# A one-core Perceiver kernel: VectorE's masked minimum, context splits, loads and the tail's shares in another order

## The chip, the cores and the metric

One NeuronCore of a Trainium2 chip runs one launch. The metric is the device time of the launch in microseconds, the median of several runs. Engines: TensorE (PE; PEld is its weight load), VectorE (DVE), ScalarE (ACT), GpSimd (POOL) and SyncE (SP), whose queue here issues nearly all DMAs.

## The reference

64 query rows of 512 attend to a context of 6272 rows, with 32 query heads over 8 key/value heads of 128, rotary positions and an additive mask; then come a block with a masked 512x512 weight and a block that mixes four streams with a matrix made doubly stochastic by 50 Sinkhorn rounds.

```python
x = x + xattn(layernorm(x), ctx, ctx, mask, wq, wk, wv, wo)
#   q = rope(x @ wq), k = rope(ctx @ wk), v = ctx @ wv
#   out = softmax(q k^T / sqrt(128) + mask) v, then out @ wo
x = x + gelu(layernorm(x) @ ((w1 @ w2.T) * sparse_mask) + b2)
x = x + mix(layernorm(x))      # H_res = sinkhorn_log(logits, 50 rounds, tau 0.1)
#   u = -logsumexp(Z + v), v = -logsumexp(Z + u), 50 times; H_res = exp(Z + u + v)
```

## The kernel before

**Blocks, units, slots.** The context is worked on in seven blocks (`b`) of 896 rows, each of seven tiles of 128 rows. A block has four units (`g`, `UNITS`) of two key/value heads; a slot (`s`) is one head, `h` counts heads over all blocks. Blocks 1 to 5 are called `middle`, block 0 `first` or `start`, block 6 `last`. Every float32 operand of a matmul is held as a high and a low part, and each product is three matmuls (`split_matmul`, lines 625 to 627).

**A slot.** TensorE computes the scores of a head in two halves (`pe_scores`, `i` 0 and 1) into one pair of banks `p_s`. VectorE's `mask_scores` (L1370) adds the mask, writes the negated scores to SBUF and folds their minimum into the running one `n_run`. ScalarE's `act_exp` takes the exponential and its sums and makes the high plane (`act_plane`), VectorE the low plane (`plane_low`, L1354); both planes are transposed by DMA (`turn_probs`) and scaled to `pt_hi` and `pt_lo` by ScalarE (`act_pt`); then TensorE multiplies them with the values (`pe_pv`). The second half of the scores may only be written once `mask_scores` of the first is done. `acc_scale` (L1394) and `acc_add` (L1399), together `sums()`, rescale a head's accumulator by factors that SyncE's queue spreads over the partitions (`row_of_factors`, `spread_factors`) and add the product; the next head's `pe_pv` waits for the add, the next `spread_factors` for the scale. `keep_sums` (L1382) folds in the sums of the exponentials. Keys of the next unit are projected in four pieces (`pe_project_k`); VectorE's `k_rope` (L1339 to L1341) and GpSimd's `rotate` (L1214 to L1219) apply the rotary positions and split them. Values are projected in pieces (`values`), split by ScalarE (L953) and VectorE (L1347).

**The next block's context.** `load_ctx` fetches a tile into one of four buffers `ctx_raw` (tile `t` takes buffer `t % 4`), so tile 4 can be fetched once tile 0 is split by ScalarE (`ctx_hi`, L1022) and VectorE (`ctx_lo`, L1308), tile 5 after tile 1, tile 6 after tile 2. TensorE's first key piece of a block needs tiles 0 to 3, the second needs all seven. `load_rope` fetches the cosine and sine tables (2 x 448 KB), which the next block's first `k_rope` needs.

**Order of the work.** It is written out by hand, in program order, for each engine: `pe_slot`, `act_slot`, `dve_slot`, `pool_unit`, and `sp_block` for the queue. Each instruction waits for counting semaphores; what stands behind a waiting one on the same engine waits too.

**The tail.** The output projection runs over 32 heads with a weight in nine parts (`WO_FIRST`: heads 0, 4, 7, 11, 15, 18, 22, 25, 29). `act_wo_hi(i)` makes the high part, `wo_low(i)` the low one, on GpSimd (L1245) for 0, 1 and 2, on VectorE (L1428) for the others; `acc_normalise`, `act_acc_hi` and `acc_low` (L1440) do the same for the accumulators, two heads' groups at a time. TensorE stops after head 17 for the last `pe_pv`. The Sinkhorn rounds are a chain of 98 scans on 64x4x8 elements: a step is `sink_scan` (L1653), then `sink_quotients`, a copy (L1658) and a reciprocal (L1659) that read the scan's result `sx` and write different columns of `sq`, which the next scan reads. Behind it VectorE and ScalarE both branch on a flag that says whether the long form is needed; with these inputs it is not.

Of the kernel before, what the change touches and what calls it, by code (L numbers as in the profile page):

```python
# [24 lines left out]
TOK = 64  # L25
# [25 lines left out]
SPREAD_FLOOR = 80.0  # L51
assert NB * BK == KEYS and UNITS == 4
# [104 lines left out]
def perceiver(nc, A):  # L157
    with ExitStack() as ctx:
# [255 lines left out]
        kz_ready = sem("kz_ready")  # L414
        inv_spread = sem("inv_spread")
        acc_normal = sem("acc_normal")


# [40 lines left out]
        def _(sp):  # L459
# [67 lines left out]
            for h in range(HKV):  # L527
                if h + 3 < HKV:
                    for r in range(3):
                        load_stage(3 * (h + 3) + r)  # L530
                if h == HKV - 1:
                    load_mask(1)
                turn_probs(h, 0)
                if h == HKV - 2:
                    load_rope(1)
                turn_probs(h, 1)
                row_of_factors(h)
                spread_factors(h)
                if h == HKV - 3:
                    for t in range(4):  # L540
                        load_ctx(sp, 1, t)
                if h == HKV - 2:
                    for t in range(4, KT):
                        load_ctx(sp, 1, t)

            def sp_block(b):

                for h in range(HKV):
                    if h == HKV - 1:
                        load_mask(b + 1)  # L550
                    if h == HKV - 2:
                        load_ctx(sp, b + 1, 4)
                    turn_probs(HKV * b + h, 0)
                    if h == HKV - 2:
                        load_rope(b + 1)
                        load_ctx(sp, b + 1, 5)
                    turn_probs(HKV * b + h, 1)
                    row_of_factors(HKV * b + h)
                    if h < 2:
                        for t in range(2 * h, 2 * h + 2):  # L560
                            load_ctx(sp, b + 1, t)
                    if h == HKV - 2:
                        load_ctx(sp, b + 1, 6)
                    spread_factors(HKV * b + h)
# [443 lines left out]
        def _(act):  # L1008
# [32 lines left out]
            def act_slot(b, g, s, prev=True, last=False):  # L1041
# [23 lines left out]
                if s == 0 and g == UNITS - 1:  # L1065
                    if start:
                        values(0)
                    elif not last:
                        split_ctx(2, 3)
                    act_exp(act, b, g, s, 1)  # L1070
                    act_plane(act, b, g, s, 1)
                    if last:
                        act_wo_hi(act, 2)
                        act_pt(act, h, 0)
                    elif start:
                        values(1)
                        split_ctx(0, 1)
                        values(2)
                        split_ctx(2, 3)
                        act_pt(act, h, 0)  # L1080
                        values(3)
                        split_ctx(4)
                        values(4)
                        split_ctx(5)
                        values(5, 6)
                    else:
                        act_pt(act, h, 0)
                        values(0, 1)
                        split_ctx(4, 5)
                        values(2)  # L1090
# [14 lines left out]
                else:  # L1105
# [4 lines left out]
                    if middle and g == UNITS - 2:  # L1110
                        values(3)
                        split_ctx(0, 1)
# [23 lines left out]
            act_wo_hi(act, 7)  # L1136
            act_acc_hi(act, 3)
            act_wo_hi(act, 8)
# [29 lines left out]

            act.wait_ge(dve_step, DVE_FLAG)
# [18 lines left out]
        def _(pool):  # L1188
# [58 lines left out]
            def pool_unit(b, g):  # L1247
# [7 lines left out]
                if b == NB - 1 and g == 2:  # L1255
                    wo_low(0)
                elif b == NB - 1 and g == 3:
                    for i in (2, 1):
                        wo_low(i)
# [21 lines left out]
        def _(dve):  # L1281
# [161 lines left out]
            def dve_slot(b, g, s, prev=True, last=False):  # L1443
# [25 lines left out]
                def sums():  # L1469
                    acc_scale(h - 1, ph)  # L1470
                    acc_add(h - 1, ph)
# [3 lines left out]
                if s == 0:  # L1475
                    if middle and g == UNITS - 1:
                        split_ctx(0)
# [34 lines left out]
                    else:  # L1512
                        split_ctx(1, 2)
                        plane_low(b, g, s, 1)
                        keep_sums(h, g, s)
                        sums()
                        values(0)
                        split_ctx(3)
                        values(1)
                        split_ctx(4, 5)  # L1520
# [14 lines left out]
                else:  # L1535
# [17 lines left out]
                    sums()  # L1553
                    if not last:
                        keep_sums(h, g, s)
# [15 lines left out]
            wo_low(4)  # L1571
# [3 lines left out]
            wo_low(6)  # L1575
# [79 lines left out]
            def sink_quotients():  # L1655
                def to_rows(n):
                    return sx[:, n:n + NS - 1, 7].unsqueeze(1).to_broadcast([TOK, NS, NS - 1])
                nc.vector.tensor_copy(sq[:, :, 2:7:2], to_rows(1)).then_inc(sk_linear, 1)  # L1658
                nc.vector.reciprocal(sq[:, :, 1:7:2], to_rows(0)).then_inc(sk_linear, 1)  # L1659
# [15 lines left out]
            sink_quotients()  # L1675
# [9 lines left out]
            sink_quotients()  # L1685
# [6 lines left out]
            for n in range(2, 2 * SINK - 1):  # L1692
                dve.wait_ge(sk_linear, 3 * n)
                sink_scan(n % 2)
                dve.wait_ge(sk_linear, 3 * n + 1)
                if n < 2 * SINK - 2:
                    sink_quotients()
            done = 6 * SINK - 5
# [91 lines left out]
```

## Time and profile before

| what | us |
|---|---|
| median of 3 runs (lowest, highest) | 996.85 (996.51, 999.02) |
| the profiled execution | 997.14 |
| its span | 995.4 |
| TensorE matmul busy | 912.1 (92%) |
| VectorE busy | 743.0 (75%) |
| ScalarE busy | 564.6 (57%) |
| GpSimd busy | 433.9 (44%) |

The span is what the trace covers; 1.7 us lie around it. Matmuls are pipelined, so their busy times overlap. In a timeline row the columns are start, length, engine, line, operation, output and inputs, and in brackets the idle time before it with what ended it. A blocked instruction that has been issued counts as busy. A row of waits gives the total, the number of times and the longest.

### The profile page before, as it was taken

What the parts mean: (1) busy time and instruction counts of PE and PEld (TensorE: products, weight loads), DVE (VectorE), ACT (ScalarE), POOL (GpSimd) and SP (SyncE); (2) the same over time, 40 slices, a digit from 0 to 9 for tenths busy, and PEclk for the clock granted to TensorE, in tenths of its full rate; (3) what the DMA queues carried; (4) which work ended last, traced back from release to release, by engine and by line L of the source; (5) the groups of instructions that cost most, each with busy time, mean ns of one, the idle gap of its engine ahead of it and who ended that gap; (6) DMA issues with size and microseconds to landing.
All of it is one profiled execution on the core that took longest, in us unless ns stands there. A gap on an engine that the chain in (4) does not pass through costs nothing.

```text
span 995.4 us, 15171 instructions
## 1 busy us (share of the span) xinstructions
PE 912.1 (92%) x5057; PEld 806.0 (81%) x5057; DVE 743.0 (75%) x1452; ACT 564.6 (57%) x881; POOL 433.9 (44%) x373
## 2 busy tenths in 40 slices
PE   6999999999999999999999999999999999998500
PEld 5999998889888888888888888888888888866300
DVE  6466776777786778877787776878778678766787
ACT  2365555656666666666666565766666665674200
POOL 3674560455443455544445454255543357530000
PEclk9999999999999999999999999999999999999655
DMA  9578665564465545656565545566437568692000
GB/s 277 133 141 183 133 90 113 109 117 67 68 155 89 97 81 93 126 105 92 71 134 95 104 81 85 117 104 112 77 67 148 109 127 151 122 242 81 1 0 6
DMA packets 272733, 107.03 MB, mean 108 GB/s; under 512 B 219280, under 2 KB 264080, under 8 KB 272656
## 3 DMA queue, kind: packets, MB, share of 16 engines
q1 hardware_dynamic: 270544, 105.01, 55.1%
q10 hardware_dynamic: 2112, 1.05, 0.4%
q8 instruction: 41, 0.67, 0.3%
q14 instruction: 36, 0.29, 0.2%
HBM read 54.45 MB, written 0.19 MB: 55 GB/s over the span
## 4 chain that ended last, share of the span: by engine, by line
PE 72%; DVE 11%; DMA 6%; issue 3%; ACT 3%; SPq 3%; POOL 2%; DVEq 0%; ACTq 0%; POOLq 0%
PE p_kv L625 15%; PE p_kv L626 15%; PE p_kv L627 15%; PE p_o L627 4%; PE p_o L626 4%; PE p_o L625 4%; PE p_s L627 4%; PE p_s L625 4%; PE p_s L626 4%; DMA ctx_raw<-in_ctxT 3%; DVE sx L1653 2%; PE p_f L697 2%; SPq L487 2%; DVE sq L1658 2%; DVE sq L1659 1%
## 5 line engine op out<-in xcount | busy, mean ns | idle before, releaser
L1214 POOL TENSOR_TENSOR rc<-rc,rs 128x512 f32<-128x512 f32 x112 | 161.7, 1444 | 382.0 <-DVE rs L1341 382.0
L1354 DVE SCALAR_TENSOR_TENSOR planes<-scores,planes 128x896 f16<-128x896 f32 x112 | 132.6, 1183 | 69.1 <-ACT planes L980 68.0
L625 PE MATMUL p_kv<-ct_hi,wk_hi 128*128 128x384 f32 (+1 forms) x440 | 160.9, 366 | 5.5 <-DVE ct_lo L1308 4.2
L625 PE MATMUL p_kv<-wv_hi,ct_hi 128*128 128x512 f32 (+1 forms) x448 | 163.4, 365 | 0.7 <-POOL wv_lo L1196 0.7
L626 PE MATMUL p_kv<-wv_lo,ct_hi 128*128 128x512 f32 (+1 forms) x448 | 163.3, 365 | 0.0
L627 PE MATMUL p_kv<-wv_hi,ct_lo 128*128 128x512 f32 (+1 forms) x448 | 162.3, 362 | 0.0
L627 PE MATMUL p_kv<-ct_hi,wk_lo 128*128 128x384 f32 (+1 forms) x440 | 159.6, 363 | 0.0
L626 PE MATMUL p_kv<-ct_lo,wk_hi 128*128 128x384 f32 (+1 forms) x440 | 159.5, 363 | 0.0
L1370 DVE CUSTOM_DVE_ANT_0 scores<-p_s,mask_sb,n_run 128x896 f32<-128x896 f32 x112 | 128.3, 1146 | 40.5 <-PE p_s L627 39.6
L963 ACT ACTIVATE pt_hi<-turned 128x896 fp32r<-128x896 f16 x112 | 105.8, 945 | 65.4 <-PE p_o L627 45.9
L1219 POOL TENSOR_TENSOR kt_lo<-rc,kt_hi 128x512 fp32r<-128x512 f32 x112 | 133.4, 1191 | 9.0
L973 ACT ACTIVATE scores<-scores,n_run 128x896 f32<-128x896 f32 x112 | 115.4, 1031 | 0.0
L625 PE MATMUL p_o<-pt_hi,v_parts 128*128 128x256 f32 x392 | 111.3, 284 | 0.0
L627 PE MATMUL p_o<-pt_hi,v_parts 128*128 128x256 f32 x392 | 110.9, 283 | 0.0
L626 PE MATMUL p_o<-pt_lo,v_parts 128*128 128x256 f32 x392 | 110.7, 282 | 0.0
L980 ACT ACTIVATE planes<-scores 128x896 f16<-128x896 f32 x112 | 106.6, 952 | 3.5
L963 ACT ACTIVATE pt_lo<-turned 128x896 fp32r<-128x896 f16 x112 | 105.3, 940 | 4.7 <-DMA turned<-planes 4.5
L953 ACT ACTIVATE v_parts<-p_kv 128x512 fp32r<-128x512 f32 x100 | 57.9, 585 | 87.5 <-PE p_kv L627 47.1
L1339 DVE TENSOR_TENSOR rc<-p_kv,cos_sb 128x512 f32<-128x512 f32 x112 | 69.3, 618 | 39.5 <-PE p_kv L627 38.7
L1217 POOL CAST kt_hi<-rc 128x512 fp32r<-128x512 f32 x112 | 94.5, 843 | 7.2
L1347 DVE TENSOR_TENSOR v_parts<-p_kv,v_parts 128x512 fp32r<-128x512 f32 x100 | 67.7, 677 | 37.5 <-ACT v_parts L953 37.0
L627 PEld LDWEIGHTS p_kv<-wv_hi,ct_lo 128*128 128x128 f32 x448 | 84.6, 189 | 13.8
(195 smaller groups left out, 1758.6 us busy)
## 6 DMA issues: line engine op xcount, KB each, us to landing
ctx_raw<-in_ctxT SPq DMA_DIRECT2D x42, 256.0 KB, 5.9
stage<-in_wq SPq DMA_DIRECT2D x16, 512.0 KB, 7.3
fac_all<-fac_row SPq DMA_DIRECT2D x55, 128.0 KB, 4.2
turned<-planes SPq DMA_TRANSPOSE x224, 3.0
cos_sb<-in_cosT SPq DMA_DIRECT2D x7, 448.0 KB, 4.0
sin_sb<-in_sinT SPq DMA_DIRECT2D x7, 448.0 KB, 4.7
mask_sb<-in_mask SPq DMA_DIRECT2D x14, 224.0 KB, 3.6
stage<-in_wk SPq DMA_DIRECT2D x4, 512.0 KB, 6.1
```

The lines of the kernel that those rows point to most:

```text
L625: nc.tensor.matmul(out, w_hi, x_hi, start=start, stop=False)
L626: nc.tensor.matmul(out, w_hi, x_lo, start=False, stop=False)
L627: return nc.tensor.matmul(out, w_lo, x_hi, start=False, stop=stop)
L963: nc.scalar.activation(dst[:, :, q], turned[:, i, plane, :, :], ACT.Copy, scale=1.0 / LIFT).then_inc(ready, 1)
L973: nc.scalar.activation(scores[:, i, :], scores[:, i, :], ACT.Exp, bias=n_run[:, b % 2, c], scale=-1.0, accum_out=rsum[:, c]).then_inc(prob ...
L980: nc.scalar.activation(planes[:, i, 0, :], scores[:, i, :], ACT.Copy, scale=LIFT).then_inc(plane_hi_ready, 1)
L1214: nc.gpsimd.tensor_tensor(rc[:, i // 2, f], rc[:, i // 2, f], rs[:, i // 2, f], ALU.add).then_inc(k_rotated, 1)
L1217: nc.gpsimd.tensor_copy(kt_hi[:, i // 2, f], rc[:, i // 2, f]).then_inc(k_hi_ready, 1)
L1219: nc.gpsimd.tensor_tensor(kt_lo[:, i // 2, f], rc[:, i // 2, f], kt_hi[:, i // 2, f].bitcast(F32), ALU.subtract).then_inc(k_lo_ready, 1)
L1339: nc.vector.tensor_tensor(rc[:, i // 2, f], src[:, 0:n], cos_sb[:, f], ALU.mult)
L1354: nc.vector.scalar_tensor_tensor(out=planes[:, i, 1, :], in0=scores[:, i, :], scalar=LIFT, in1=planes[:, i, 0, :], op0=ALU.mult, op1=ALU.s ...
L1370: nc.vector.tensor_tensor_reduce(out=scores[:, i, :], in0=p_s[:, :, :].rearrange("p f n -> p (f n)")[:, 0:BK], in1=mask_sb[:, :], scale=-1 ...
```

## The change

**Loads (`sp_block` and the first block).** In slot 6 of a middle block tiles 4 and 5 are both loaded ahead of the first pair of transposes, tile 6 between the two pairs, and the tables behind both pairs, ahead of the factor row. In block 0 the tables move from between the pairs to behind the factor row, and tiles 4 to 6 ahead of them and of the spreading of the factors.

**Splits and sums in middle blocks.** ScalarE splits tile 2 at the end of unit 2 with tiles 0 and 1, and interleaves tiles 4 and 5 with the values. VectorE leaves `sums` and `keep_sums` out of the second slot of unit 2; the sums stand behind the first `mask_scores` of unit 3 (`sums(2)`), followed by the splits of tiles 0 and 1, and the keeping behind that slot's second `plane_low`. Tile 2 follows alone, tile 4 is drawn ahead of a value split.

**Output projection.** The low parts 4 and 6 of the weight go from VectorE to GpSimd, behind its parts 2 and 1. ScalarE's high part 8 stands ahead of the accumulators' last high part.

**Chain of scans.** From step 16 (`SHARED`) on the copy is made by ScalarE, 82 times, ahead of its read of the flag; the scan waits for it (`sums_copied`) and for its own engine. Steps before 16 stay on VectorE.

```diff
+SHARED = 16
...
+        sums_copied = sem("sums_copied")
...
+        def scaled(n):
+            return 3 * n if n <= SHARED else 3 * SHARED + 2 * (n - SHARED)
+        def sums_to_rows(n):
+            return sx[:, n:n + NS - 1, 7].unsqueeze(1).to_broadcast([TOK, NS, NS - 1])
...
                 turn_probs(h, 0)
-                if h == HKV - 2:
-                    load_rope(1)
                 turn_probs(h, 1)
                 row_of_factors(h)
+                if h == HKV - 2:
+                    for t in range(4, KT):
+                        load_ctx(sp, 1, t)
+                    load_rope(1)
                 spread_factors(h)
                 if h == HKV - 3:
                     for t in range(4):
-                        load_ctx(sp, 1, t)
-                if h == HKV - 2:
-                    for t in range(4, KT):
                         load_ctx(sp, 1, t)
...
                         load_mask(b + 1)
                     if h == HKV - 2:
                         load_ctx(sp, b + 1, 4)
+                        load_ctx(sp, b + 1, 5)
                     turn_probs(HKV * b + h, 0)
                     if h == HKV - 2:
+                        load_ctx(sp, b + 1, 6)
+                    turn_probs(HKV * b + h, 1)
+                    if h == HKV - 2:
                         load_rope(b + 1)
-                        load_ctx(sp, b + 1, 5)
-                    turn_probs(HKV * b + h, 1)
                     row_of_factors(HKV * b + h)
                     if h < 2:
                         for t in range(2 * h, 2 * h + 2):
                             load_ctx(sp, b + 1, t)
-                    if h == HKV - 2:
-                        load_ctx(sp, b + 1, 6)
                     spread_factors(HKV * b + h)
...
                     elif not last:
-                        split_ctx(2, 3)
+                        split_ctx(3)
                     act_exp(act, b, g, s, 1)
                     act_plane(act, b, g, s, 1)
...
                         act_pt(act, h, 0)
-                        values(0, 1)
-                        split_ctx(4, 5)
+                        values(0)
+                        split_ctx(4)
+                        values(1)
+                        split_ctx(5)
                         values(2)
...
                     if middle and g == UNITS - 2:
                         values(3)
-                        split_ctx(0, 1)
+                        split_ctx(0, 1, 2)
...
             act_wo_hi(act, 5)
             act_wo_hi(act, 6)
             act_wo_hi(act, 7)
+            act_wo_hi(act, 8)
             act_acc_hi(act, 3)
-            act_wo_hi(act, 8)
...
+            for n in range(SHARED, 2 * SINK - 2):
+                act.wait_ge(sk_linear, scaled(n) + 1)
+                nc.scalar.activation(sq[:, :, 2:7:2], sums_to_rows(1), ACT.Copy).then_inc(sums_copied, 1)
             act.wait_ge(dve_step, DVE_FLAG)
             again = act.value_load(wide_flag[0:1, 0:1])
...
                 elif b == NB - 1 and g == 3:
-                    for i in (2, 1):
+                    for i in (2, 1, 4, 6):
                         wo_low(i)
...
-                def sums():
-                    acc_scale(h - 1, ph)
-                    acc_add(h - 1, ph)
+                def sums(back=1):
+                    acc_scale(h - back, (ph + 1 - back) % HKV)
+                    acc_add(h - back, (ph + 1 - back) % HKV)
                 middle = 0 < b < NB - 1
                 mask_scores(b, g, s, 0)
                 if s == 0:
                     if middle and g == UNITS - 1:
-                        split_ctx(0)
+                        sums(2)
+                        split_ctx(0, 1)
                     if prev:
                         k_rope(b, g, 3)
                     plane_low(b, g, s, 0)
...
-                        split_ctx(1, 2)
+                        split_ctx(2)
                         plane_low(b, g, s, 1)
+                        keep_sums(h - 1, g - 1, 1)
                         keep_sums(h, g, s)
                         sums()
                         values(0)
-                        split_ctx(3)
+                        split_ctx(3, 4)
                         values(1)
-                        split_ctx(4, 5)
+                        split_ctx(5)
...
                     keys(2)
-                    sums()
-                    if not last:
-                        keep_sums(h, g, s)
+                    if not (middle and g == UNITS - 2):
+                        sums()
+                        if not last:
+                            keep_sums(h, g, s)
...
             acc_normalise(2)
             wo_low(3)
             acc_low(2)
-            wo_low(4)
             wo_low(5)
             acc_add(h, HKV - 1)
             acc_normalise(3)
-            wo_low(6)
             wo_low(7)
             acc_low(3)
             wo_low(8)
...
-            def sink_quotients():
-                def to_rows(n):
-                    return sx[:, n:n + NS - 1, 7].unsqueeze(1).to_broadcast([TOK, NS, NS - 1])
-                nc.vector.tensor_copy(sq[:, :, 2:7:2], to_rows(1)).then_inc(sk_linear, 1)
-                nc.vector.reciprocal(sq[:, :, 1:7:2], to_rows(0)).then_inc(sk_linear, 1)
+            def sink_place():
+                nc.vector.tensor_copy(sq[:, :, 2:7:2], sums_to_rows(1)).then_inc(sk_linear, 1)
+            def sink_invert():
+                nc.vector.reciprocal(sq[:, :, 1:7:2], sums_to_rows(0)).then_inc(sk_linear, 1)
...
-            sink_quotients()
+            sink_place()
+            sink_invert()
...
             for n in range(2, 2 * SINK - 1):
-                dve.wait_ge(sk_linear, 3 * n)
+                dve.wait_ge(sk_linear, scaled(n))
+                if n > SHARED:
+                    dve.wait_ge(sums_copied, n - SHARED)
                 sink_scan(n % 2)
-                dve.wait_ge(sk_linear, 3 * n + 1)
+                dve.wait_ge(sk_linear, scaled(n) + 1)
+                if n < SHARED:
+                    sink_place()
                 if n < 2 * SINK - 2:
-                    sink_quotients()
-            done = 6 * SINK - 5
+                    sink_invert()
+            done = scaled(2 * SINK - 2) + 1
```

## Rows read from the trace of the kernel before

**Rows 1.** Waits of TensorE: us in total, times, longest us

```profile
PE p_kv L625 <- DVE ct_lo L1308: 4.2, 4, 1.6
PE p_s L625 <- DVE n_run L1370: 3.4, 6, 0.6
...
PE p_kv L625 <- DVE v_parts L1347: 1.2, 1, 1.2
```

**Rows 2.** Timeline, TensorE, block 1, unit 3: start, us, instruction, idle before

```profile
267.89 0.33 PE L627 MATMUL p_s<-kt_hi,qt_lo 128*128 128x384 f32 x1
...
270.95 0.50 PE L625 MATMUL p_s<-kt_hi,qt_hi 128*128 128x512 f32 x1 [0.64 <-DVE n_run L1370]
```

**Rows 3.** Timeline, VectorE, the same stretch

```profile
268.10 0.43 DVE L1394 TENSOR_TENSOR acc<-acc,fac_all 128x256 f32<-128x256 f32 x1
268.63 0.42 DVE L1399 TENSOR_TENSOR acc<-acc,p_o 128x256 f32<-128x256 f32 x1
268.97 0.86 DVE L1382 SCALAR_TENSOR_TENSOR l_run<-l_run,fac,rsum 128x1 f32<-128x1 f32 x2
269.75 1.14 DVE L1370 CUSTOM_DVE_ANT_0 scores<-p_s,mask_sb,n_run 128x896 f32<-128x896 f32 x1
...
275.98 2.43 DVE L1308 TENSOR_TENSOR ct_lo<-ctx_raw,ct_hi 128x512 fp32r<-128x512 f32 x2
```

**Rows 4.** Timeline, SyncE's queue, end of block 0 and block 1

```profile
154.81 0.53 SPq L493 DMA_DIRECT2D fac_row<-fac  x1
...
159.11 0.94 SPq L454 DMA_DIRECT2D ctx_raw<-in_ctxT  x2
...
282.51 0.38 SPq L454 DMA_DIRECT2D ctx_raw<-in_ctxT  x1
```

**Rows 5.** DMA issues: KB each, median us from issue to landing

```profile
ctx_raw<-in_ctxT SPq DMA_DIRECT2D x42, 256.0 KB, 5.9
```

**Rows 6.** Timeline, VectorE, one step of the chain of scans

```profile
932.06 0.22 DVE L1653 TENSOR_TENSOR_SCAN sx<-sq,kz_col 64x32 f32<-64x32 f32 x1
932.31 0.17 DVE L1658 COPY sq<-sx 64x12 f32<-64x12 f32 x1
932.39 0.22 DVE L1659 RECIPROCAL sq<-sx 64x12 f32<-64x12 f32 x1
```

**Rows 7.** Busy time of L1653 by stretch: length, then busy us and count

```profile
939.65:987.48 47.83, 17.71 (x82) 0.50 0.00 0
```

**Rows 8.** Timeline, VectorE and ScalarE, ahead of the scans

```profile
927.02 0.13 DVE L1609 TENSOR_SCALAR mv<-mv 64x1 f32<-64x1 f32 x1
927.19 0.15 DVE L1612 TENSOR_SCALAR gg<-gg 64x1 f32<-64x1 f32 x1
...
928.60 0.17 DVE L1628 TENSOR_SCALAR sh<-sh 64x16 f32<-64x16 f32 x1
928.79 0.21 ACT L1147 ACTIVATE kk<-sh 64x16 f32<-64x16 f32 x1 [4.17 <-DVE sh L1628]
...
929.04 0.16 DVE L1671 TENSOR_REDUCE sx<-kk 64x4 f32<-64x16 f32 x1
```

**Rows 9.** Timeline, GpSimd and VectorE, around the output projection

```profile
884.29 3.43 POOL L1245 TENSOR_TENSOR wo_early_lo<-wo_early,wo_hi_v 128x1536 fp32r<-128x1536 f32 x1 [6.44 <-ACT wo_hi_v L997]
...
886.92 1.08 DVE L1394 TENSOR_TENSOR acc<-acc,fac_all 128x256 f32<-128x256 f32 x1 [1.69 <-DMA fac_all<-fac_row]
...
892.64 2.28 DVE L1428 TENSOR_TENSOR wo_ct_lo<-wo_ct,wo_hi_ct 128x2048 fp32r<-128x2048 f32 x1
...
899.52 2.29 DVE L1428 TENSOR_TENSOR wo_kt_lo<-wo_kt,wo_hi_qt 128x2048 fp32r<-128x2048 f32 x1 [1.39 <-ACT wo_hi_qt L997]
```

**Rows 10.** Timeline, TensorE, the same stretch

```profile
898.18 0.50 PE L872 MATMUL p_kv<-wo_hi_ct,acc 128*128 128x512 f32 x1 [0.89 <-DVE wo_ct_lo L1428]
...
905.35 0.50 PE L872 MATMUL p_kv<-wo_hi_qt,acc 128*128 128x512 f32 x1 [1.14 <-DVE wo_kt_lo L1428]
...
907.88 0.69 PE L872 MATMUL p_kv<-wo_hi_qt,acc 128*128 128x512 f32 x1 [1.34 <-DVE acc L1440]
```

More of the change, by code:

```diff
@@ L1692, in _ @@
             for n in range(2, 2 * SINK - 1):
-                dve.wait_ge(sk_linear, 3 * n)
+                dve.wait_ge(sk_linear, scaled(n))
+                if n > SHARED:
+                    dve.wait_ge(sums_copied, n - SHARED)
                 sink_scan(n % 2)
-                dve.wait_ge(sk_linear, 3 * n + 1)
+                dve.wait_ge(sk_linear, scaled(n) + 1)
+                if n < SHARED:
+                    sink_place()
                 if n < 2 * SINK - 2:
-                    sink_quotients()
-            done = 6 * SINK - 5
+                    sink_invert()
+            done = scaled(2 * SINK - 2) + 1
             nc.vector.reciprocal(uu[:, :], sx[:, :, 7]).then_inc(sk_linear, 1)
```

## The prediction

> **What bounds the kernel now.** I read the page's busy shares first, where TensorE leads by far, and its slices, nearly full until nine tenths of the span. Then I read who TensorE waits for [rows 1]. Inside the seven blocks its idle time is small and has three causes: 3.4 us for the masked minimum, 4.2 us for `ct_lo`, 1.2 us for `v_parts`. Everything else in the blocks hides under TensorE, so there a part of the change is worth only what it takes out of these rows. Behind the blocks comes a second stage, the output projection, where TensorE waits for weights split by VectorE, and a third, the chain of scans, where VectorE alone counts: 82 of its scans take 47.83 us [rows 7], 583 ns each. The profiled execution took 997.14 us, 0.29 us over the median of 996.85; I take differences against its trace and put them on the median.
>
> **Part 1, the minimum ahead of the sums (blocks 1 to 5, unit 3).** TensorE finishes the scores at 267.89+0.33 = 268.22. VectorE, however, first does the accumulator's scale and add and two keeps of the sums, from 268.10 to about 269.75, and only then the minimum [rows 2, 3]. TensorE, which needs that minimum before it overwrites the score banks, idles 0.64 us [rows 2]. The change starts the minimum at about 268.25, 1.5 us sooner; the wait of 0.64 goes entirely, since 1.5 is more. Next late is nothing: TensorE's own matmuls stand in line. Five blocks give 5 x 0.64 = 3.2 us, the rest of the 3.4 lies in the last block, which is not touched.
>
> Behind the minimum now stand scale and add (0.43+0.42 us), then two context splits in place of one, then the rotary products and the next minimum. A split takes 0.7 us, but up to 1.4 where GpSimd works beside it: two took 2.43 us at 275.98 [rows 3]. Scale, add and the second split, about 0.85+0.7 to 1.4, less the 1.5 us of the earlier start, put the second minimum between 0 and 0.8 us later than before; I take 0.55. The two keeps come further back and add 0.35. The planes, the transposes and the values behind them shift by as much. TensorE has the products with the values and three value projections (some 12 us) in front before it needs any of it, and I count at least 0.7 us of slack on each of tile 3's split, the first value split and the next minimum. Also held up: the spreading of the next factors, which waits for the scale, by 1.3 us; it is used some 10 us later. Cost 0, at worst 0.4 us a block (2.0 in all).
>
> **Part 2, splits and loads.** Tile 6 of the next block is the last to be loaded: its load goes out at 282.51, behind two pairs of transposes, the rotary tables and the factor row [rows 4]. A load takes 5.9 us to land [rows 5], then come both splits, and TensorE waits. With three tiles split sooner, tiles 4 and 5 are loaded ahead of the first transposes and tile 6 right after the third tile's split, at about 277.7. That is 4.8 us sooner, against stalls of at most 1.6 us (four of them, 4.2 us together [rows 1]), so the whole 4.2 goes. ScalarE splits a third tile ahead of the probabilities, which delays these by about 0.6 us; it idles after them in the old order, so part 1's slack covers it. The transposes are issued no later, since their planes are written after the waits that the loads add. The tables are now issued about 5 us later, at about 281.5, and land by about 287; they are needed at about 287. If they slip by 1 us, the first rotary product slips too, and TensorE still has another projection and the values' products to do.
>
> In the first block the loads stood behind the spreading of the factors: 159.11, while the factor row went at 154.81 [rows 4]. Now the tables no longer stand ahead of the second pair of transposes, and the loads go directly behind the factor row, at about 153.5: over 5 us sooner, and the 1.2 us for `v_parts` [rows 1] goes. The tables follow at 157, needed at 170: cost 0. Spreading the factors keeps its time, since it had waited for the row's landing.
> Blocks together: 3.2+4.2+1.2 = 8.6 us, between 5 and 8.6.
>
> **Part 3, the copy in the chain of scans.** A step is scan, copy, reciprocal: the copy starts 0.25 us after the scan, the reciprocal 0.08 after the copy (they overlap), the next scan 0.25 after that [rows 6]. From step 16 on, 82 copies move to ScalarE. On VectorE 0.08 us of the 0.583 go, leaving 0.50. Beside it runs scan, ScalarE's copy, scan. The nearest rows: an operation of VectorE starting at 928.60 (0.17 long) releases ScalarE at 928.79, 0.02 to 0.03 after its end; ScalarE's 64x16 exponential takes 0.21 and releases VectorE at 929.04, 0.04 after its end [rows 8]. So scan 0.22 + 0.03 + 0.20 to 0.21 + 0.04 = 0.49 to 0.50: a tie, ScalarE just in time. I take 0.501 to 0.502: 82 x 0.082 = 6.7 us. If ScalarE is 0.02 late, 82 x 0.062 = 5.1.
>
> The scan now has two waits, its own engine's and ScalarE's. L1612 has just this pair, its own engine's result fresh and ScalarE's long there, and starts 0.17 after L1609, which takes 0.13: a gap of 0.04, as with one wait [rows 8]. I take 0 for the second wait. The accumulator's add, which also has two waits, starts 0.10 after its scale's end, 268.10+0.43 to 268.63 [rows 3]; that is the upper bound, 0.07 a step. The Trainium skill ("Advanced Engine Details and Errata", Miscellaneous Facts) speaks against the change here: it puts the reading of a semaphore's value by a sequencer at 50 to 100 ns. By it the sum for part 3 would be anything from 2.7 us gained to 1.4 lost; the gap of 0.04 in rows 8 does not agree with it.
>
> On ScalarE the read of the flag and the branch now stand behind the 82 copies. VectorE still has a reciprocal, a scan and six small operations to do before ScalarE's final weights are wanted, by rows 6 over 1.5 us. Cost 0, at worst 1.
>
> **Part 4, two weight splits to GpSimd.** This takes 2 x 1.7 us from VectorE, and its waits cost TensorE 0.89, 1.14 and 1.34 us [rows 10]. I still take 0. A split of 1536 columns on GpSimd takes 3.43 us, and the two engines exclude each other: GpSimd's split ran 884.29 to 887.72, and VectorE's scale, 0.43 us elsewhere [rows 3], was issued at 886.92 and took 1.08, so it ended 0.28 after GpSimd did [rows 9]. So GpSimd's part 4 can only start when VectorE's part 3 lets go at 892.64+2.28 = 894.92, ends at 898.4, and TensorE starts it at 898.5, where it started at 898.18 [rows 10]. Part 6 waits for VectorE's part 5 (899.52+2.29 = 901.8 [rows 9]), ends at 905.2; TensorE started it at 905.35. VectorE's part 7 and the last accumulator splits, blocked until 905.2, end where they did, near 907.8, and the third wait stays at 907.88 [rows 10]. Bounds: if nothing excludes anything, TensorE gets part 6 about a microsecond sooner, VectorE 3.4 us, and together some 3 us are gained; if GpSimd gets in one operation later, 1.5 us are lost. Putting ScalarE's last split ahead of the last accumulator's costs nothing: VectorE is still busy.
>
> **Sum.** 8.6+6.7+0 = 15.3 us: 996.85-15.3 = 981.6 us.
>
> **The rivals.**
> - A, each scan pays for its two waits, or ScalarE's copy for its hops, 0.07 us a step more: part 3 is worth 6.7-5.7 = 1.0, total 987.3. For it the add's gap of 0.10; against it L1612.
> - B, the ends of blocks stay late: VectorE, which works through scale, splits and values without a break, becomes the one that TensorE waits for, 0.6 us a block: 981.6+3 = 984.6. For it the splits of 2.43 us; against it the slack of 0.7.
> - C, the exclusion doesn't bite in the tail: 978.6. Against it rows 9.
> - D, the change does not do what it says in the blocks: the stalls only move to the rotary tables or a later split, and of 8.6 us 1.5 remain: 988.7. Against it: TensorE ran a whole block-end without a `ct_lo` stall, since five ends gave four waits [rows 1].
> - E, slower: ScalarE's round in the scans sets the step. It decides against the kernel once it loses the 8.6 us that the blocks give: 8.6/82 = 0.105, so from 0.583+0.105 = 0.69 us a step, which would need hops of 0.13 each way where rows 8 show 0.03. At 0.75 the total is 996.85-8.6+82 x 0.167 = 1001.9.
>
> **How the numbers follow.** Forecast 0.58, A 0.14, B 0.12, C 0.06, D 0.07, E 0.03. Predicted is the forecast, 981.6. Its own bounds are 980.5 to 984. With A and B taken in, the range is 979.5 to 987.8; C, D and E are left out, 0.16 together. A measurement of this kernel tells 0.3% (3 us) from no change: faster 0.96, same 0.02, slower 0.02.
>
> **What would show it.** Right: no wait of TensorE for L1370 in unit 3 of blocks 1 to 5 and none for `ct_lo` or `v_parts`; scans from step 16 on at 0.50 us; in the tail waits of about 1.2, 0.9 and 1.3 us, with GpSimd's splits starting where VectorE's end. Wrong: scans at 0.55 or more (A), new waits of TensorE for values, tables or the minimum near the blocks' ends (B, D), GpSimd's splits running beside VectorE's (C). The prediction fails most easily on the tie of part 3, since 10 ns a step are 0.8 us.

## The result, and the profile after

The changed kernel took **982.44 us** (median of 4 runs, 981.44 to 983.41) against 996.68 for the kernel before: a ratio of **0.9853, 95% interval 0.9834 to 0.9871**. The forecast was 981.6 in a range of 979.5 to 987.8. The profiled execution took 982.13 us with a span of 980.3 us, 15.1 us shorter than the 995.4 of before. The head of its page (busy us, share of the span, instructions):

```profile
span 980.3 us, 15253 instructions
...
PE 908.8 (93%) x5057; PEld 806.3 (82%) x5057; DVE 733.1 (75%) x1368; ACT 579.7 (59%) x963; POOL 444.4 (45%) x375
...
PE 87%; DVE 5%; ACT 3%; issue 2%; POOL 1%; DMA 1%; SPq 0%; DVEq 0%; ACTq 0%; POOLq 0%
```

TensorE does the same work; 84 operations have left VectorE and 82 have come to ScalarE. In the chain that ended last (the last line) TensorE has 87% where it had 72%, and DMA 1% where it had 6%. Who TensorE waits for between 34 and 900 us (us in total, times, longest), to be read beside [rows 1] and [rows 10]:

```profile
PE p_s L821 <- DVE l_inv L1543: 2.0, 1, 2.0
PE p_kv L881 <- DVE acc L1454: 1.3, 1, 1.3
PE p_kv L881 <- POOL wo_kt_lo L1259: 0.8, 1, 0.8
PE p_s L634 <- DVE n_run L1384: 0.4, 1, 0.4
```

All waits for `ct_lo` and `v_parts` and five of the six for the minimum are gone; the 0.4 lies in the last block. To place the 15.1 us I cut both traces at the same five events:

| stretch, us | before | after | less |
|---|---|---|---|
| start to the first product of the values' projection (behind `wv_lo`) | 33.98 | 33.04 | 0.94 |
| from there to the product that waits for `l_inv`: the blocks | 850.59 | 839.27 | 11.32 |
| to the transposes of `xn`: the output projection | 32.92 | 31.20 | 1.72 |
| to the first scan of the loop | 13.99 | 13.64 | 0.35 |
| the loop of scans | 56.00 | 55.32 | 0.68 |
| to the end | 7.92 | 7.83 | 0.09 |

So the total was forecast well, but not its parts: the blocks gave 11.3 us instead of 8.6, the scans 0.7 instead of 6.7, and 3.1 us lie in stretches for which the sum had nothing. The start isn't touched by the change; its end lay between 32.2 and 34.0 us in all the profiles here, whatever the kernel.

**The scans.** A step of the changed kernel on VectorE and ScalarE, in steady state (start, length):

```profile
934.81 0.22 DVE L1674 RECIPROCAL sq<-sx 64x12 f32<-64x12 f32 x1
935.13 0.22 DVE L1668 TENSOR_TENSOR_SCAN sx<-sq,kz_col 64x32 f32<-64x32 f32 x1
935.38 0.22 DVE L1674 RECIPROCAL sq<-sx 64x12 f32<-64x12 f32 x1
...
934.81 0.22 ACT L1182 ACTIVATE sq<-sx 64x12 f32<-64x12 f32 x1 [0.35 <-DVE sx L1668]
935.38 0.22 ACT L1182 ACTIVATE sq<-sx 64x12 f32<-64x12 f32 x1 [0.35 <-DVE sx L1668]
```

ScalarE's copy starts together with the reciprocal, 0.03 after the scan's end, and ends with it, at 935.03. The hops (from VectorE's scan to ScalarE's copy and back) are as cheap as [rows 8] said. Yet the scan begins 0.10 after both, where [rows 6] show 0.03. The step is 0.570 instead of 0.50: rival A's number. Over the last 82 steps (length, then busy us and count of the scans):

```profile
925.45:972.47 47.02, 17.78 (x83) 0.50 0.00 0
```

That is 0.81 us less than the 47.83 of [rows 7].

**The output projection.** GpSimd's two added splits and VectorE's operations beside them:

```profile
881.49 4.54 POOL L1259 TENSOR_TENSOR wo_ct_lo<-wo_ct,wo_hi_ct 128x1536 fp32r<-128x1536 f32 x1 [6.04 <-ACT wo_hi_ct L1006]
888.64 4.25 POOL L1259 TENSOR_TENSOR wo_kt_lo<-wo_kt,wo_hi_qt 128x1536 fp32r<-128x1536 f32 x1 [2.61 <-ACT wo_hi_qt L1006]
...
880.37 2.28 DVE L1442 TENSOR_TENSOR wo_ct_lo<-wo_ct,wo_hi_ct 128x2048 fp32r<-128x2048 f32 x1
883.43 3.22 DVE L1454 TENSOR_TENSOR acc<-acc,acc 128x256 fp32r<-128x256 f32 x2 [0.78 <-ACT acc L1013]
887.23 2.29 DVE L1442 TENSOR_TENSOR wo_kt_lo<-wo_kt,wo_hi_qt 128x2048 fp32r<-128x2048 f32 x1 [0.57 <-ACT wo_hi_qt L1006]
...
891.51 3.53 DVE L1442 TENSOR_TENSOR wo_rope_lo<-wo_rope,wo_hi_wk 128x2048 fp32r<-128x2048 f32 x1
894.96 0.75 DVE L1454 TENSOR_TENSOR acc<-acc,acc 128x256 fp32r<-128x256 f32 x2
```

GpSimd's split at 881.49 is 4.54 long instead of 3.43 [rows 9]: VectorE's ends at 882.65, and 3.38 remain. In turn VectorE's two accumulator splits, 0.75 at 894.96, take 3.22 at 883.43 and end at 886.65, 0.62 after GpSimd has ended at 886.03. At 888.64 and 891.51 the same is seen again. These operations exclude each other, as the prediction had it.

### The profile page after: what moved, and what is told of

The parts are those of the page before. It is cut to its first block, busy times and chain, and to the rows that moved or that the text cites. A ratio compares the mean times of both kernels' runs of the same rounds, so it can differ in the third digit from the quotient of the medians.

```text
span 980.3 us, 15253 instructions
## 1 busy us (share of the span) xinstructions
PE 908.8 (93%) x5057; PEld 806.3 (82%) x5057; DVE 733.1 (75%) x1368; ACT 579.7 (59%) x963; POOL 444.4 (45%) x375
## 4 chain that ended last, share of the span: by engine, by line
PE 87%; DVE 5%; ACT 3%; issue 2%; POOL 1%; DMA 1%; SPq 0%; DVEq 0%; ACTq 0%; POOLq 0%
PE p_kv L634 18%; PE p_kv L635 18%; PE p_kv L636 18%; PE p_o L636 5%; PE p_o L635 5%; PE p_o L634 5%; PE p_s L636 4%; PE p_s L635 4%; PE p_s L634 4%; DVE sx L1668 2%; PE p_f L706 2%; ACT sq L1182 2%; DMA stage<-in_wk 1%; PE p_kv L881 1%; PE p_kv L882 1%
## 5 line engine op out<-in xcount | busy, mean ns | idle before, releaser
L1231 POOL CAST kt_hi<-rc 128x512 fp32r<-128x512 f32 x112 | 96.7, 863 | 7.2
L636 PEld LDWEIGHTS p_kv<-wv_hi,ct_lo 128*128 128x128 f32 x448 | 84.6, 189 | 13.8
```

Of the source, the lines that this page charges most:

```text
L636: return nc.tensor.matmul(out, w_lo, x_hi, start=False, stop=stop)
L1231: nc.gpsimd.tensor_copy(kt_hi[:, i // 2, f], rc[:, i // 2, f]).then_inc(k_hi_ready, 1)
```

## The experiments

**e1: the copies back on VectorE.** All else is as in the changed kernel.

```diff
-SHARED = 16
+SHARED = 2 * SINK - 2
```

> The changed kernel with all copies of the chain of scans back on VectorE. In the changed kernel's trace a step from 16 on takes 0.570 us (scan to reciprocal 0.25, reciprocal to scan 0.32) where it took 0.583. If that is all, part 3 is worth 82 x 0.013 = 1.1 us and this kernel takes about 983.5 us. If part 3 were worth the 6.7 us of the prediction, it would take 989.

Measured 984.21 us, ratio 0.9873 (0.9844 to 0.9902), against 0.9853; step 0.583. Part 3 is worth 1.8 us by the medians, which is inside the intervals of the two ratios, and 0.8 by the two traces' loops (56.13 and 55.32 us). The rest of the gain is elsewhere.

**e2: one semaphore.** ScalarE's copy raises the same semaphore as VectorE's reciprocal, so the scan needs a single wait for the same two results.

```diff
-            return 3 * n if n <= SHARED else 3 * SHARED + 2 * (n - SHARED)
+            return 3 * n
...
-                nc.scalar.activation(sq[:, :, 2:7:2], sums_to_rows(1), ACT.Copy).then_inc(sums_copied, 1)
+                nc.scalar.activation(sq[:, :, 2:7:2], sums_to_rows(1), ACT.Copy).then_inc(sk_linear, 1)
...
-                if n > SHARED:
-                    dve.wait_ge(sums_copied, n - SHARED)
```

> ScalarE's copy and VectorE's reciprocal count on one semaphore, so that the scan has one wait in place of two; order and engines as in the changed kernel. Theory W (the second wait costs 0.07 us a step): steps of 0.50 us, 82 x 0.07 = 5.7 us less, about 976.7. Theory H (the way from ScalarE back to VectorE costs it): steps stay at 0.57, about 982.4.

Measured 978.08 us, ratio 0.9804 (0.9769 to 0.9839). Its steps on VectorE:

```profile
934.91 0.22 DVE L1674 RECIPROCAL sq<-sx 64x12 f32<-64x12 f32 x1
935.17 0.22 DVE L1668 TENSOR_TENSOR_SCAN sx<-sq,kz_row 64x32 f32<-64x32 f32 x1
935.42 0.22 DVE L1674 RECIPROCAL sq<-sx 64x12 f32<-64x12 f32 x1
```

The gap ahead of the scan is 0.03 to 0.04 again, the step 0.507, the last 82 scans take 41.55 us. ScalarE's copy is the same in place and length. So it isn't the hops that cost 0.065 a step, it is the second wait.

**e3 and e6: a second wait that is met long ago.** The kernel before, with a wait on ScalarE's table added in each step, once behind the wait for VectorE's own result and once ahead of it.

```diff
                 dve.wait_ge(sk_linear, 3 * n)
+                dve.wait_ge(kz_ready, 1)
                 sink_scan(n % 2)
```

> The kernel before, with a second wait ahead of each scan from step 2 on, for a semaphore of ScalarE that has long been there; no copy is moved. Theory W: reciprocal to scan 0.32 in place of 0.25, 97 steps, 6.8 us more, about 1003.5. Theory H: 0.25, no change, 996.7.

```diff
+                dve.wait_ge(kz_ready, 1)
                 dve.wait_ge(sk_linear, 3 * n)
                 sink_scan(n % 2)
```

> The kernel before, with a wait on a semaphore that was met long ago (ScalarE's kz table) ahead of the wait for VectorE's own reciprocal, in every scan step; in the earlier run it stood behind it and cost nothing. Theory P (only fresh signals cost): step stays 0.583, time as before. Rival R (of two waits the one that is written second is carried out as an instruction of its own, and it costs 0.07 when it is the fresh one): reciprocal to scan 0.32, step 0.65, 96 x 0.07 = 6.7 us slower than before.

Both have 15267 instructions where the kernel before has 15171: the second wait is an instruction of its own, 96 of them. A step of e3, then one of e6:

```profile
941.39 0.22 DVE L1659 RECIPROCAL sq<-sx 64x12 f32<-64x12 f32 x1
941.64 0.22 DVE L1653 TENSOR_TENSOR_SCAN sx<-sq,kz_col 64x32 f32<-64x32 f32 x1
```

```profile
941.14 0.22 DVE L1659 RECIPROCAL sq<-sx 64x12 f32<-64x12 f32 x1
941.46 0.22 DVE L1653 TENSOR_TENSOR_SCAN sx<-sq,kz_row 64x32 f32<-64x32 f32 x1
```

In e3 the scan still comes 0.25 after the reciprocal's start: step 0.583, 1002.10 us, ratio 1.0016 (0.9988 to 1.0044); the 1002.10 is near the 1003.5 of theory W, but the kernel before took 999.38 beside it, and e3's surplus lies in its blocks (table below), not in its loop. In e6 it comes 0.32 after: step 0.653, 1002.72 us, ratio 1.0048 (1.0026 to 1.0071). The loops, 55.99 and 62.70 us long, differ by 6.7. The same two waits cost nothing or 0.07, by which is written last. The fresh one (its signal comes only just before it is needed), written last, costs 0.07.

The traces show why. Line 1694 of both kernels is the wait that is written last, and it is the one that is an instruction of its own. Here is the one of the step shown, for e3, then for e6 (number, length in ns, first and last start):

```profile
L1694 DVEq EVENT_SEMAPHORE  x1: 21/21/21, 941.3 to 941.3; - x1
```

```profile
L1694 DVEq EVENT_SEMAPHORE  x1: 21/21/21, 941.4 to 941.4; - x1
```

In e3 it is carried out at 941.32, ahead of the reciprocal's start, and is over when the scan's other wait is met. In e6 it stands at 941.40, 0.04 after the reciprocal's end, and the scan starts 0.064 after it. In the changed kernel it is the wait for ScalarE (L1712): it is carried out at 935.06, 0.03 after the copy's and the reciprocal's end, and again the scan starts 0.064 later.

**e5: the changed kernel's two waits swapped.**

```diff
-                dve.wait_ge(sk_linear, scaled(n))
                 if n > SHARED:
                     dve.wait_ge(sums_copied, n - SHARED)
+                dve.wait_ge(sk_linear, scaled(n))
```

> The changed kernel, with VectorE's two waits ahead of a scan written the other way round: ScalarE's copy first, its own reciprocal second. Theory P (two waits whose signals are both fresh cost a second hand-over, in whichever order they stand): the step stays 0.570, reciprocal to scan 0.32, time 982. Rival Q (it is the wait for ScalarE's copy standing last that costs, because it is looked at only after the first is met; if it stands first it has been met together with VectorE's own): reciprocal to scan 0.25, step 0.507, time 977.

Measured 983.38 us, ratio 0.9862 (0.981 to 0.9913), reciprocal to scan 0.32 as in the changed kernel. The instruction of its own is now the wait for the reciprocal. Both waits are fresh, so in either order a fresh one is written last, and neither order saves anything.

**e7 and e8: parts 1 and 2, each alone on the kernel before.** e7 has `sums(2)` behind the minimum of unit 3 and the late `keep_sums`, and none of the splits or loads. e8 has the splits and loads, and the sums where they were.

```diff
                     if middle and g == UNITS - 1:
+                        sums(2)
                         split_ctx(0)
...
-                    sums()
-                    if not last:
-                        keep_sums(h, g, s)
+                    if not (middle and g == UNITS - 2):
+                        sums()
+                        if not last:
+                            keep_sums(h, g, s)
```

> The kernel before, with part 1 of the change alone: in blocks 1 to 5 the masked minimum of unit 3 stands ahead of the sums of unit 2. Theory S (a stall of TensorE costs more than the idle time shown, because its matmuls overlap: 0.81 + 0.11 = 0.92 for the 0.64 shown): 5 x 0.92 = 4.6 us less than before, the five n_run waits of 0.6 gone. Rival (a stall costs what it shows): 5 x 0.64 = 3.2 us less. Second rival (the slack of part 1 is eaten by the ctx_lo waits right behind it, which are set by VectorE's order): these waits grow from 1.1 and the gain is under 1.5 us.

```diff
                     if middle and g == UNITS - 1:
-                        split_ctx(0)
+                        split_ctx(0, 1)
```

> The kernel before, with part 2 alone: context's first three tiles split sooner and their loads ahead of the tables. Theory S: the four ctx_lo waits and the v_parts wait (5.4 us shown) are gone and give 5.4 + 5 x 0.28 = 6.8 us. Rival (they cost what they show): 5.4 us. Second rival (without part 1 the masked minimum comes later still, since VectorE splits a tile more ahead of it): the n_run waits grow from 0.6 and take back part.

TensorE's waits in the blocks, first of e7, then of e8:

```profile
PE p_kv L625 <- DVE ct_lo L1308: 6.4, 3, 2.4
PE p_kv L625 <- DVE v_parts L1347: 1.8, 1, 1.8
PE p_s L625 <- DVE n_run L1370: 0.3, 1, 0.3
```

```profile
PE p_s L624 <- DVE n_run L1371: 3.2, 5, 0.7
PE p_s L811 <- DVE l_inv L1528: 1.9, 1, 1.9
```

e7 took 997.25 us, ratio 0.9995 (0.9972 to 1.0018): part 1 alone gains nothing that can be measured, though its five waits are gone. The time comes back ahead of `ct_lo`, 6.4 us where [rows 1] have 4.2, and of `v_parts`: with tile 6 loaded late, a TensorE that comes sooner waits longer for it. My second rival for e7, then, though by the load and not by VectorE's order: at the end of block 1 VectorE itself is idle ahead of the tile's split, since the load went out at 280.86 and ScalarE's half of the split, which waited for it, had to come first.

```profile
287.33 0.69 DVE L1308 TENSOR_TENSOR ct_lo<-ctx_raw,ct_hi 128x512 fp32r<-128x512 f32 x1 [3.07 <-ACT ct_hi L1022]
```

e8 took 988.14 us, ratio 0.9912 (0.9888 to 0.9937): 8.8 us, where I had expected 6.8. On top of it, part 1 takes the last five waits out. Together with e6 and e3, which have the blocks of before, the traces price a stall (the blocks: from the first product of the values' projection to the one that waits for `l_inv`; the wait of 0.2 to 0.4 for the minimum in the last block, which nearly every profile has, is left out of the count):

| kernel | stalls in the blocks, shown us | the blocks, us | over after |
|---|---|---|---|
| after | 0 | 839.27 | 0 |
| e8 | 5, 3.2 | 843.95 | 4.7 |
| e7 | 4, 8.2 | 849.58 | 10.3 |
| before | 10, 8.6 | 850.59 | 11.3 |
| e6 | 11, 11.5 | 855.09 | 15.8 |
| e3 | 11, 11.8 | 858.59 | 19.3 |

e8 is the clean one: five stalls shown at 0.64 each make 4.7, or 0.94 each. The stretch from which [rows 2] are taken lets it be worked out:

```profile
269.80 0.33 PE L626 MATMUL p_kv<-ct_lo,wk_hi 128*128 128x384 f32 x1
269.97 0.34 PE L627 MATMUL p_kv<-ct_hi,wk_lo 128*128 128x384 f32 x1
270.95 0.50 PE L625 MATMUL p_s<-kt_hi,qt_hi 128*128 128x512 f32 x1 [0.64 <-DVE n_run L1370]
271.29 0.39 PE L626 MATMUL p_s<-kt_lo,qt_hi 128*128 128x512 f32 x1
271.52 0.39 PE L627 MATMUL p_s<-kt_hi,qt_lo 128*128 128x512 f32 x1
```

The last matmul ahead of the stall starts at 269.97, and its neighbours follow each other every 0.17, so the next would have started at 270.14; it started at 270.95, 0.81 later. And it takes 0.34 to its successor instead of 0.23. That is 0.92. TensorE's 5057 matmuls come in the same order in all these kernels, so it can be checked without a model: matched one by one with those of the changed kernel, the matmuls of e8 fall behind by 0.90 to 0.92 us at each of the five stalls, those of before by 1.35, 1.85, 0.85 and 1.04 at the four stalls for `ct_lo`, shown as 1.14, 1.61, 0.63 and 0.80. The idle time shown begins at the modelled end of a matmul that overlaps the next one, so each stall costs 0.22 to 0.28 more than it shows: before, at most 8.6 + 10 x 0.28 = 11.4. By the same rule e6 should be at 14.6 and e3 at 14.9. What they have over that is the clock, after long waits (columns: stretch, busy us and count of each engine, then granted clock, DMA share, GB/s; e3):

```profile
167.00:173.00 6.00, 6.00 (x20) 4.98 (x21) 4.75 (x8) 4.95 (x9) 0.00 (x0) 0.72 0.02 4
292.40:298.20 5.80, 5.74 (x27) 5.67 (x28) 5.71 (x9) 5.30 (x10) 3.66 (x3) 0.71 0.24 64
650.30:656.00 5.70, 5.69 (x27) 5.61 (x28) 5.61 (x9) 5.26 (x9) 3.61 (x3) 0.70 0.21 57
```

Behind its waits of 1.99, 2.17 and 1.91 us TensorE's granted clock was 0.70 to 0.72 on average, where 0.5 is 1.2 GHz and 1.0 is 2.4. Matched as above, the matmuls lose 1.5 to 1.6 us in each of the three stretches beyond what the stall itself takes; that accounts for the 4.4. e6 has one, behind a wait of 1.85. e7 has none in its blocks, behind waits of 2.29 and 2.36. Matched one by one, its four stalls cost 2.03, 1.99, 2.53 and 2.58, together 9.1 of its 10.3 us. Most of the rest are five small ones that no row of waits shows: in each of blocks 1 to 5 a product of the values' projection in unit 3 starts some 0.15 late.

**e4: the tail undone.** The changed kernel with splits 4 and 6 back on VectorE and ScalarE's last split behind the accumulator's.

```diff
-                    for i in (2, 1, 4, 6):
+                    for i in (2, 1):
```

> The changed kernel with part 4 undone (low parts 4 and 6 back on VectorE, ScalarE's high part 8 back behind the accumulators). My theory: the two engines exclude each other, part 4 is worth 0 and the 1.7 us by which the projection got shorter are TensorE's clock, so 982 to 984, the difference depending only on where the clock falls. Rival C: part 4 is worth 1.7 us, 984.1, with waits of TensorE of 0.9, 1.1 and 1.3 us at the same clock as in the changed kernel.

Measured 983.42 us, ratio 0.9859 (0.9829 to 0.9889). From the wait for `l_inv` to the transposes of `xn` it took 31.57 us. The other profiles with the old tail and a full clock behind its third wait took 31.31 (e3), 31.34 (e8) and 31.56 (e6). Those with the new tail took 31.14 to 31.20 (the changed kernel, e1, e2, e5) and 31.52 (e10). By these part 4 is worth between -0.2 and 0.4 us there. From the transposes to the first scan of the loop every old tail took 13.98 to 14.02 us and every new one 13.64, and 0.13 of that comes back in the loop's first step; by what, no run shows. The 32.92 of before, and 33.14 in e7, have TensorE's clock low behind the third wait of the tail. Before, then after in the same place:

```profile
907.80:913.50 5.70, 5.62 (x19) 4.48 (x20) 2.11 (x4) 0.00 (x0) 0.00 (x0) 0.70 0.00 0
```

```profile
895.40:901.10 5.70, 5.67 (x34) 4.92 (x35) 3.57 (x5) 0.00 (x0) 0.00 (x0) 1.00 0.00 0
```

The new tail doesn't keep that away: e9 below has it too, and took 32.75. The clock fell there in two of six profiles with the old tail and in one of six with the new.

**e9 and e10: a better version.** e10 is e2 once more, on another chip; e9 is e2 with the copies handed over from step 11 on.

```diff
-SHARED = 16
+SHARED = 11
```

> One semaphore for both engines as in the earlier run, and the copies handed to ScalarE from step 11 on instead of 16. ScalarE's copy for ybr ended at 923.58 in the changed kernel, when VectorE was in step 12 at 0.583 a step from 917.15, so from step 11 on VectorE waits for it once, by some 0.2 us. Theory P: five more steps at 0.507 instead of 0.583 give 0.4 us, less that wait: 0.2 us under the kernel with one semaphore, about 977.8, which no median can tell from it; the step there 0.507 from the 12th on. Rival (ScalarE, once late, stays late, since its own round of wait, copy and signal is as long as the step): step above 0.507 for the rest, up to 0.57, 982.

> The kernel with one semaphore once more, on another chip: step 0.507 from 16 on, 82 x 0.065 = 5.3 us under the changed kernel, about 977; waits of TensorE in the blocks 0 but for the last unit's 0.2 to 0.4. Rival (the gain of the first run was the chip's): 982.

e10 took **976.08 us**, ratio 0.9784 (0.9766 to 0.9802), step 0.507: the best version. By the medians it is 6.4 us better than the change, e2 4.4. In both kernels the loop is 5.5 us shorter than in the change (49.85 against 55.32); what is over or short of that lies outside it. e9 took 977.97 us, ratio 0.9801 (0.9782 to 0.9819). Its first handed-over scan waits for ScalarE, which is still at `ybr`:

```profile
924.94 0.22 DVE L1668 TENSOR_TENSOR_SCAN sx<-sq,kz_row 64x32 f32<-64x32 f32 x1 [0.71 <-ACT sq L1182]
```

After that the step is 0.507 as well. It waits once, 0.7 us more than in step, for 5 x 0.076 = 0.4 gained: its loop is 0.3 us longer than e10's (50.14 against 49.85). Of the other 2.2 us between the two spans 1.2 lie in the projection with its low clock, 0.5 in the start and 0.5 in the blocks.

## Why the prediction was right

**The total was right, by errors that cancel.** In the traces the scans gave 6.0 us less than the sum had, the blocks 2.7 more, and 3.1 came from stretches that the sum put at nothing: the start 0.9, the output projection 1.7, the rest 0.4. That they add up to 15.1 against the 15.3 forecast is luck. Point by point:

- **What bounds the kernel.** Right: three stages, and in the blocks only TensorE's waits count. What I took for their worth was wrong: the idle time shown, 8.6 us. It was 11.3, the term of the sum sized too low by 0.22 to 0.28 a stall. The stretch of [rows 2] held the evidence, unread: 0.81 between a start that was due and the one that came, and a longer first matmul.
- **Part 1.** The waits went as forecast, nothing else became late: in the changed kernel block 1's two minima of unit 3 start at 265.81, right behind the scores, and 272.78, and TensorE next writes scores at 279.61. 5 x 0.64 = 3.2 was 4.7 (five stalls of 0.92 and 0.1 besides), as the step from e8 to the changed kernel shows. What I didn't see is that it depends on part 2: alone (e7) it gives nothing.
- **Part 2.** The loads are early enough and no wait for tables, values or `v_parts` came up. 5.4 us were forecast, 6.6 had by the traces of before and e8 (850.59-843.95), 8.8 (6.3 to 11.2) by the medians. The waits for `ct_lo` vary from run to run, 4.2 to 6.6 us in the profiles, and some of them draw a low clock behind them.
- **Part 3.** The failed step. The hops and ScalarE's work were sized well: 0.49 to 0.50 forecast, 0.507 in e2. "I take 0 for the second wait" was wrong: 0.065 a step, 5.3 of the 6.7 us, by the last 82 steps 47.02-41.55 = 5.5. The traces show the step's two waits as a separate instruction, 0.064 us ahead of the scan, and a wait in the scan itself. Both rows that I weighed against each other were good, and I asked the wrong question of them. L1612, with a gap of 0.04, has the wait for its own fresh result written first (it comes with L1609) and ScalarE's old one last. `acc_add`, with a gap of 0.10, has them the other way round: `pv_done`, then `acc_scaled`. In the changed kernel both are fresh, so it belongs to the second kind. The bound of 0.07 a step held. The Trainium skill ("Advanced Engine Details and Errata", Miscellaneous Facts) gives 50 to 100 ns for reading a semaphore's value from a sequencer, and I set that aside by L1612. The 65 to 70 ns that e2 and e6 show for a fresh signal behind another wait agree with it. The added wait of e3, which costs the step nothing, doesn't.
- **ScalarE's flag and branch** behind the copies cost nothing, as forecast: its weights wait for VectorE's `hg`.
- **Part 4.** Right in mechanism and size: 0 forecast, between -0.2 and 0.4 in the projection by the traces, and 0.2 ahead of the scans that the prediction doesn't have. GpSimd's part 4 was forecast to end 13.8 us after the product that waits for `l_inv` (898.4 less 884.57) and ended 13.7 after it, part 6 was forecast at 20.6 and ended at 20.6. The second and third waits of TensorE came at 0.77 and 1.28 (forecast 0.9 and 1.3). The first (1.2) is missing in the profile of the changed kernel, since TensorE itself was late there after a low clock behind `l_inv`; with a full clock, as in e5, it shows:

```profile
886.60 0.50 PE L881 MATMUL p_kv<-wo_hi_ct,acc 128*128 128x512 f32 x1 [1.04 <-POOL wo_ct_lo L1259]
```

- **The 1.5 us of the clock** stood in no term: the execution before had a low stretch on the path that sets the end, the one after had its own behind `l_inv`, where TensorE waited for GpSimd's split anyway. With either tail some profiles have the low stretch and most do not, so I put it down to chance of the executions, not to the change.
- **The rivals.** A was right for the scans (0.570 a step, part 3 worth 0.8 by the loops), and its total of 987.3 missed because the blocks, the tail's clock and the start gave more than the sum held. B, C, D and E didn't occur. My 0.14 for A was low: a measured gap of 0.10 stood for it, and against it a row whose difference I hadn't understood.

## What to carry to other kernels

In a chain of short operations on one engine, count the waits of each instruction and which of them are fresh: if an operation needs results of two engines, let both raise one semaphore, and if two waits must be, write the one that was met long ago last. Value a TensorE stall from the start that was due to the start that came, and add what the first matmul behind it takes longer; where two kernels have the same matmuls in the same order, match them one by one. Before booking a stall as gained, ask what the engine will reach sooner and whether that is loaded by then: part 1 is worth 4.7 us with part 2 and nothing without.

## What the runs showed of the hardware

- Two waits ahead of a VectorE instruction: with a fresh signal written first and an old one last the instruction starts 0.03 to 0.04 us after the signal's operation, with the fresh one last 0.10 (e3, e6). The wait written last is an instruction of its own of 21 ns, carried out in front of the operation; where that is what the operation still needs, the operation starts 0.064 after it (e6, the changed kernel, e5). The wait written first sits in the operation. One wait alone costs 0.03 to 0.04 (before, e2).
- TensorE's granted clock fell to 1.2 GHz for a time behind some waits: behind three of 1.9 to 2.2 us in e3's blocks and one of 1.85 in e6's, but not behind those of 2.29 and 2.36 in e7, nor behind one of 1.92 in e6. In the tail it fell behind a wait of 1.34 in the kernel before and not behind 1.35 in e8. It cost 1.4 to 1.6 us each time in the blocks of e3 and e6, where TensorE is what is waited for.
- Once in its loop VectorE of the changed kernel stood for 0.35 us more than in the steps around it, e5 in the same step and e4 42 steps later (a smaller gap of 0.07 stands there in this step); e2, e9 and e10, with 82 instructions fewer, and e3 and e6 have no such gap. What it is stays open:

```profile
942.31 0.22 DVE L1668 TENSOR_TENSOR_SCAN sx<-sq,kz_col 64x32 f32<-64x32 f32 x1 [0.45 <-DVE sq L1674]
```
